# Three PSUM banks for the spread decay of a selective scan, with its matmul queued one tile ahead

## The chip, the cores and the metric

The kernel runs on one Trainium2 chip, on eight cores that do not exchange data: two cores work on each of the four batch rows, and each of them computes the whole sequence up to the attention, and then its own half of the rows. The metric is device time in microseconds of the slowest core. Before the change it is 1067.68 us, the median of three runs (1066.74 to 1090.06).

## The reference

Input x has 4 rows of 1024 tokens with 512 channels. One layer of two blocks is computed, each on a layer norm of its input:

```
u   = rmsnorm(layernorm(x)) * norm1                      (the block's input)
z, x', B, C, dt_raw = split(u @ in_proj_w.T)             (512, 128, 128, 512, 128)
dt  = softplus(dt_raw @ dt_proj_w.T + dt_proj_b)         (512 channels)
h_t = exp(dt_t * A) * h_{t-1} + dt_t * x'_t * B_t        (16 groups x 32 channels x 32 states)
y_t = sum over states of h_t * C_t
y   = (y + x' * D) * silu(z);  r = layernorm(x) + y @ out_proj_w.T
r   = r + (silu(n @ gate.T) * (n @ up.T)) @ down.T,  n = rmsnorm(r) * norm2
x   = x + r
x   = x + attention(layernorm(x))                        (16 heads, causal, then Wp)
```

What matters here is the recurrence of h: 512 channels by 32 states are 16384 independent scans over 1024 tokens. Nothing of the numbers changes with the change: products, sums and their order in each output are the same.

## The kernel before, in words

The first stage (`stage12`) holds the change. A tile of the scan is 128 of those scans (4 channels by 32 states) over 512 tokens. The tokens have two halves (`UP = 2`), each half has four blocks (`NC`), and each block has `TILES = 32` tiles, so a half has `HALF_TILES = 128` tiles and the loop runs over 256. The tile's number is `w`, its number within the half is `i`, and `GROUP = 4` tiles form a group.

What each tile needs, by engine:

- PE spreads dt over the 128 lanes with a matmul against a 0/1 matrix (`spread_dt`, L885, into `dt_ps`), and dt times x' likewise (`spread_dtx`, L899, into `dtx_ps`). Both have two banks. Once for each group it sums h times C over the states (`sum_group`, L907, four times two matmuls in the plain float32 form, into the y bank).
- ACT makes the decay, exp(A * dt), in place in the dt bank (L580).
- DVE multiplies the spread dtx by B into `dtxB` (L700, the function `spread_b`), and runs the scan of the tile before (L717), which reads the decay from the dt bank and writes one of eight places of `h`. In the second half the multiply of each tile with `w % 4 == 3` is POOL's instead (`pooled`, L401); ACT copies its dtx out of PSUM (L589).
- POOL multiplies h by C into one of eight places of `hc` (L430).

Each engine has one program in a fixed order, written out by hand, and engines meet only in semaphores. At tile `w` DVE runs the multiply of `w`, the scan of `w-1`, and then its side work. ACT runs the exponential of `w`, possibly a copy for a tile of POOL's, and then its side work. POOL waits at each fourth tile until a sum has freed four places of `hc`; then it runs the multiply of its own tile `w+3`, and then L430 of `w`. PE at step `w` of its loop issues in this order: `spread_dt(w)`, which waits for the scan of `w-2` because it writes the same bank; the `spread_dtx` listed in `SPREADS[w]`, mostly that of `w+1`, each of which waits until the bank's reader two places back in that order is done; at `w % 4 == 1` the `sum_group` of two groups back; then side work.

The side work is placed by tile numbers. In the first half (`t == 0`) it is the projections of the input (`product`, three matmuls of 512 columns a tile: L36, L37, L38, into the two banks of `o_ps`, read by ACT's `bring` or by `tail_dt_raw`), first for this half's tokens, at tiles 1 to 30 and 35, then for the next half's from tile 44 on; the softplus for dt; and at tiles 36, 38, 40 and 42 (`TURN_AT`, `TURN_STEP`) the transposes of the next half's rows u (`turn`, L852), which ACT (`head_u`, L457) and DVE (`tail_u`, L667) read as the head and the tail of a split. In the second half (`first_half(i)`) it is the gate and out-projection of the first half's tokens (products at tiles 28 to 43), with a Silu of z at tile 17 (L513), a square root at tile 49 (L526), the scaled rows turned back into channels by transposes (L935) at the tiles of `BACK_AT`, read by ACT one tile later and by DVE three tiles later (L770), and from tile 64 on the products of eight sets of gate and up weights, one set in eight tiles (L36 to L38), with a Silu (L550), POOL's weight tails (L442), and the product of gate and up on DVE (L776) and its tail (L780).

Where the profile has `s_softplus`, `s_x_rows`, `s_staged` or `in_w_head`, that is the name of the buffer, which later work has taken over. PSUM has eight banks: `uy_ps` has one for u's transposes and one for y, `o_ps`, `dt_ps` and `dtx_ps` have two each. In the beginning, before the scans, u's four transposes take turns in the two banks of `uy_ps`; for the next half all four use its first bank, each waiting for the tail of the one before. The back transposes go to o_ps 0, o_ps 1 and the u bank in turn.

Of the kernel before, what the change touches and what calls it, by code (L numbers as in the profile page):

```python
# [12 lines left out]
P = 128  # L13
# [9 lines left out]
TT = 512  # L23
# [17 lines left out]
def stage12(nc, d, persist):  # L41
# [45 lines left out]
    BACK_AT = (57, 58, 59, 61)  # L87
# [27 lines left out]
    with ExitStack() as ctx:  # L115
# [63 lines left out]
        uy_ps = ps("uy_ps", [P, 2, TT])  # L179
        y_ps = uy_ps[:, 1, :]  # L180
        o_ps = ps("o_ps", [P, 2, TT])
        dt_ps = ps("dt_ps", [P, 2, TT])
        dtx_ps = ps("dtx_ps", [P, 2, TT])
        back_bank = lambda c: o_ps[:, c % 3, :] if c % 3 < 2 else uy_ps[:, 0, :]
        u_bank = lambda t, s: uy_ps[:, 0 if t else s % 2, :]
# [30 lines left out]
        def decay(w):  # L216
            return dt_ps[:, w % 2]
# [15 lines left out]
        with nc.Block() as block:  # L233
# [212 lines left out]
            def _(act):  # L446
# [4 lines left out]
                def head_u(t, s):  # L451
                    n = NS * t + s
                    act.wait_ge(turned, n + 1)
                    if t and s == 0:

                        act.wait_ge(out_ready, NOUT * t)
                    nc.scalar.activation(u_head[:, :, P * s:P * (s + 1)], u_bank(t, s).rearrange("p (c t) -> p c t", c=NC),  # L457
                                         ACT.Copy).then_inc(u_head_done, 1)
# [118 lines left out]
                for w in range(UP * HALF_TILES):  # L577
                    t, i = divmod(w, HALF_TILES)
                    act.wait_ge(dt_ready, w + 1)
                    nc.scalar.activation(decay(w), dt_ps[:, w % 2], ACT.Exp, scale=negA[:, i:i + 1]).then_inc(exp_done, 1)  # L580
# [16 lines left out]
                    if t == 0:  # L597
                        if i in (NORM_AT + 6, NORM_AT + 9):
                            root(1, (i - NORM_AT - 6) // 3)
                        s, j = divmod(i - TURN_AT, TURN_STEP)  # L600
                        if j == 0 and 0 <= s < NS:
                            head_u(1, s)
                        for half, name in AT:
                            if i == AT[half, name] + 1:
                                bring(half, name)
                        for half, m in SOFTS:
                            after = i - AT[half, f"dt{m}"]
                            if after == SOFT_EXP:
                                soft_exp(half, m)
                            if after == SOFT_LN:  # L610
                                soft_ln(half, m)
                            if after == SOFT_INV:
                                soft_inv(half, m)
                            if after == SOFT_HEADS:
                                part_heads(half, m)
                    else:
                        first_half(i)
# [4 lines left out]
            def _(dve):  # L622
# [41 lines left out]
                def tail_u(t, s):  # L664
                    cols = slice(P * s, P * (s + 1))
                    dve.wait_ge(u_head_done, NS * t + s + 1)
                    nc.vector.tensor_tensor(u_tail[:, :, cols], u_bank(t, s).rearrange("p (c t) -> p c t", c=NC),  # L667
# [176 lines left out]
            def _(pe):  # L844
                def turn(t, s):
                    n = NS * t + s
                    pe.wait_ge(normed, NORM_STEPS * t + 12 + s)
                    if t or s >= 2:

                        pe.wait_ge(u_tail_done, n if t else n - 1)  # L850
                    for c in range(NC):
                        last = nc.tensor.transpose(u_bank(t, s)[:, P * c:P * (c + 1)], xb[:, s, P * c:P * (c + 1)], ident[:, :])  # L852
# [28 lines left out]
                def spread_dt(w):  # L881
                    u, half, sel = place_of(w)
                    if w >= 2:
                        pe.wait_ge(scanned, w - 1)
                    nc.tensor.matmul(dt_ps[:, w % 2], spread[:, sel], dt_in[:, u, half, :], start=True, stop=True).then_inc(dt_ready, 1)  # L885
# [25 lines left out]
                def first_half(i):  # L911
# [16 lines left out]
                    if i in BACK_AT:  # L928
# [3 lines left out]
                        if c >= 3:  # L932
                            pe.wait_ge(u_tail_done, NS * UP + c - 2)
# [28 lines left out]
                spread_dtx(0)  # L962
                for w in range(UP * HALF_TILES):
                    t, i = divmod(w, HALF_TILES)
                    spread_dt(w)
                    for v in SPREADS[w]:
                        spread_dtx(v)
                    if w >= 2 * GROUP and w % GROUP == 1:
# [1299 lines left out]
```

## Time and profile before

| | us |
|---|---|
| median of three runs | 1067.68 |
| the profiled execution | 1071.33 |
| span of its slowest core (core 7) | 1069.6 |
| spans of the other cores | 1052.8 to 1065.9 |
| busy in the span: PE / DVE / ACT / POOL | 806.4 / 768.6 / 462.6 / 603.2 |
| L717, scans, 256 | 161.8 + 154.6 |
| L700, multiplies of DVE, 224 | 149.8 |
| L430, multiplies of POOL, 256 | 336.3 |
| L580, exponentials, 256 | 168.4 |
| L885 and L899, spreads, 2 x 256 | 141.6 + 119.3 |

The table is of one profiled execution, and all its numbers belong to the slowest core. The busy time of an engine is the time in which it ran something; its idle time has a releaser, the instruction on another engine whose end let it go on. The scans run from 68 us to 627 us. The chain of work that ended last, as the page has it, goes back from the last instruction to a queue of DMA issues near 897 us, and so does not tell what bounds the scan stage; that has to be read from the waits and the order of the instructions in the stage. "issue" as releaser stands for an idle time that the view could not put down to an event it recorded.

### The profile page before, as it was taken

What the parts mean: (1) busy time and instruction counts of PE and PEld (TensorE: products, weight loads), DVE (VectorE), ACT (ScalarE), POOL (GpSimd) and SP (SyncE); (2) the same over time, 40 slices, a digit from 0 to 9 for tenths busy, and PEclk for the clock granted to TensorE, in tenths of its full rate; (3) what the DMA queues carried; (4) which work ended last, traced back from release to release, by engine and by line L of the source; (5) the groups of instructions that cost most, each with busy time, mean ns of one, the idle gap of its engine ahead of it and who ended that gap; (6) DMA issues with size and microseconds to landing.
All of it is one profiled execution on the core that took longest, in us unless ns stands there. A gap on an engine that the chain in (4) does not pass through costs nothing. (4 is left out here: it accounts for less than half of the span.)

```text
span 1069.6 us, 10408 instructions; the slowest of 8 cores (1052.8 to 1069.6 us)
## 1 busy us (share of the span) xinstructions
PE 806.4 (75%) x3420; PEld 484.2 (45%) x3420; DVE 768.6 (72%) x937; ACT 462.6 (43%) x742; POOL 603.2 (56%) x413
## 2 busy tenths in 40 slices
PE   1548757778866776877888847979789994399698
PEld 1424334334422223433444425867668783255355
DVE  5259999999999979988889846174655513466854
ACT  4334754554643453466565634233234210134252
POOL 3027567667767767788898945232322754044553
PEclk9868987868956656968899977999999997679699
DMA  6351633254172361410510028332331336917001
GB/s 169 118 109 49 159 83 82 82 111 111 53 148 80 63 163 39 99 50 24 144 40 30 1 70 291 93 89 89 118 112 46 131 135 179 217 37 189 21 1 40
DMA packets 75269, 103.34 MB, mean 97 GB/s; under 512 B 7376, under 2 KB 34256, under 8 KB 75216
## 3 DMA queue, kind: packets, MB, share of 16 engines
q1 hardware_dynamic: 75216, 102.68, 36.3%
q8 instruction: 27, 0.44, 0.2%
q14 instruction: 26, 0.21, 0.1%
HBM read 72.18 MB, written 28.31 MB: 94 GB/s over the span
## 5 line engine op out<-in xcount | busy, mean ns | idle before, releaser
L430 POOL TENSOR_TENSOR s_hc<-s_h,s_C_in 128x512 f32<-128x512 f32 x256 | 336.3, 1331 | 169.2 <-DVE s_h L717 88.8
L580 ACT ACTIVATE s_dt_ps<-s_dt_ps,s_negA 128x512 f32<-128x512 f32 x256 | 168.4, 662 | 267.6 <-PE s_dt_ps L885 267.2
L885 PE MATMUL s_dt_ps<-s_dt_in,s_spread 128*128 128x512 f32 x256 | 141.6, 557 | 115.0 <-DVE s_h L717 113.7
L717 DVE TENSOR_TENSOR_SCAN s_h<-s_dt_ps,s_carry,s_dtxB 128x512 f32<-128x512 f32 x128 | 161.8, 1271 | 28.0 <-issue 27.9
L700 DVE TENSOR_TENSOR s_dtxB<-s_dtx_ps,s_B_in 128x512 f32<-128x512 f32 x224 | 149.8, 669 | 29.6 <-PE s_dtx_ps L899 29.0
L885 PEld LDWEIGHTS s_dt_ps<-s_dt_in,s_spread 128*128 128x128 f32 x256 | 57.0, 223 | 220.9 <-DVE s_h L717 198.4
L717 DVE TENSOR_TENSOR_SCAN s_h<-s_dt_ps,s_dtxB 128x512 f32<-128x512 f32 x128 | 154.6, 1208 | 0.2 <-DVE s_dtxB L700 0.2
L899 PE MATMUL s_dtx_ps<-s_dtx_in,s_spread 128*128 128x512 f32 x256 | 119.3, 487 | 36.6 <-DMA s_B_in<-B_s 24.1
L1283 POOL TENSOR_TENSOR s_w_tail<-s_raw,s_w_head 128x1536 fp32r<-128x1536 f32 (+1 forms) x20 | 58.9, 2952 | 126.6 <-ACT s_w_head L1172 108.4
L907 PE MATMUL s_uy_ps<-s_hc,s_gather 128*32 128x512 f32 x512 | 92.1, 800 | 3.3 <-POOL s_hc L430 3.3
L1930 POOL TENSOR_TENSOR s_row_sum<-s_row_sum,s_prob 128x1536 f32<-128x1536 f32 (+1 forms) x12 | 46.4, 3870 | 79.1 <-PE s_y_ps L2101 66.8
L899 PEld LDWEIGHTS s_dtx_ps<-s_dtx_in,s_spread 128*128 128x128 f32 x256 | 59.6, 233 | 53.3 <-issue 24.5
L1985 DVE TENSOR_REDUCE s_mx<-s_s_ps 128x1 f32<-128x512 f32 (+1 forms) x80 | 45.5, 595 | 30.9 <-PE s_s_ps L2065 25.0
L36 PE MATMUL s_o_ps<-x_head,in_w_head 128*128 128x512 f32 x136 | 61.8, 454 | 4.8 <-DVE s_dt_w_tail L792 3.8
L37 PE MATMUL s_o_ps<-x_tail,in_w_head 128*128 128x512 f32 x136 | 56.9, 418 | 0.0
L401 POOL TENSOR_TENSOR s_dtxB<-s_x_repeated,s_B_in 128x512 f32<-128x512 f32 x32 | 41.5, 1296 | 27.3 <-PE s_uy_ps L907 19.3
L36 PE MATMUL s_gu_ps<-x_head,s_w_head 128*128 128x512 f32 x112 | 46.7, 417 | 13.2 <-ACT s_gate_up_squares L1249 9.0
L2085 PE MATMUL s_e_ps<-s_q_stack,s_k_stack 98*128 98x512 f32 (+3 forms) x128 | 46.6, 427 | 12.8 <-DMA s_q_stack<-s_nm_t 12.8
L38 PE MATMUL s_o_ps<-x_head,in_w_tail 128*128 128x512 f32 x136 | 55.7, 410 | 0.0
L2062 PE MATMUL s_s_ps<-s_k_stack,s_q_stack 96*128 96x512 f32 (+1 forms) x80 | 40.0, 534 | 16.6 <-DMA s_k_stack<-k_s 13.6
L36 PE MATMUL s_acc_ps<-s_w_head,in_w_head 128*128 128x512 f32 x88 | 36.6, 416 | 14.5 <-POOL s_w_tail L1283 13.8
L36 PEld LDWEIGHTS s_o_ps<-x_head,in_w_head 128*128 128x128 f32 x136 | 27.9, 205 | 41.7 <-issue 30.8
(328 smaller groups left out, 1590.6 us busy)
## 6 DMA issues: line engine op xcount, KB each, us to landing
s_C_in<-C_s SPq DMA_DIRECT2D x32, 256.0 KB, 7.1
s_k_stack<-k_s SPq DMA_DIRECT2D x9, 512.0 KB, 14.8
dt_s<-s_parts SPq DMA_DIRECT2D x32, 128.0 KB, 2.4
dtx_s<-s_parts SPq DMA_DIRECT2D x32, 128.0 KB, 2.5
s_dt_in<-dt_s SPq DMA_DIRECT2D x8, 512.0 KB, 6.1
s_dtx_in<-dtx_s SPq DMA_DIRECT2D x8, 512.0 KB, 7.0
k_s<-s_k_out SPq DMA_DIRECT2D x8, 512.0 KB, 2.8
s_raw<-down_w SPq DMA_DIRECT2D x15, 256.0 KB, 4.5
```

Source lines behind the costliest of these rows:

```text
L36: nc.tensor.matmul(out, w_head, x_head, start=first, stop=False)
L37: nc.tensor.matmul(out, w_head, x_tail, start=False, stop=False)
L38: return nc.tensor.matmul(out, w_tail, x_head, start=False, stop=last)
L430: nc.gpsimd.tensor_tensor(hc[:, w % 8], h[:, w % 8], C_in[:, it % 2, v % 4], ALU.mult).then_inc(multiplied, 1)
L580: nc.scalar.activation(decay(w), dt_ps[:, w % 2], ACT.Exp, scale=negA[:, i:i + 1]).then_inc(exp_done, 1)
L700: nc.vector.tensor_tensor(dtxB[:, w % BRING], dtx_ps[:, POSITION[w] % 2], B_in[:, it % 2], ALU.mult).then_inc(b_done, 1)
L717: nc.vector.tensor_tensor_scan(h[:, w % 8], decay(w), dtxB[:, w % BRING], start, ALU.mult, ALU.add).then_inc(scanned, 1)
L885: nc.tensor.matmul(dt_ps[:, w % 2], spread[:, sel], dt_in[:, u, half, :], start=True, stop=True).then_inc(dt_ready, 1)
L899: nc.tensor.matmul(dtx_ps[:, n % 2], spread[:, sel], dtx_in[:, u, half, :], start=True, stop=True).then_inc(dtx_ready, 1)
L907: last = nc.tensor.matmul(y_ps[STATE * r:STATE * (r + 1), :], gather[:, q], hc[:, (GROUP * g + r) % 8], start=q == 0, stop=q == TILES // G ...
L1283: nc.gpsimd.tensor_tensor(tail, source, head.bitcast(F32), ALU.subtract).then_inc(w_ready, 1)
L2085: nc.tensor.matmul(e_ps[:, hh, cols], k_st[0:QK + 2, it, hh, P * blk:P * (blk + 1)], q_st[0:QK + 2, it, hh, first_query(blk):OWN], start=T ...
```

## The change

`dt_ps` gets a third bank, and the decay of tile `w` lies in bank `w % 3`. `spread_dt(w)` waits for the scan of `w-3`, and PE issues it at the end of step `w-1`'s spreads instead of at the start of step `w`: behind the `spread_dtx` of that step and ahead of its `sum_group` and side work. The bank comes from `uy_ps`, which shrinks to `y_ps`: u's transposes now use the two banks of `o_ps` in turn, for both halves. For that, in the next half's `turn` the first two wait until the projections before them are read out, and the third and fourth for the tail two places back; ACT's `bring` is moved ahead of its `head_u` in a tile. The back transposes have only the two banks of `o_ps`, so the third waits for the tail of the first, and `BACK_AT` moves the last two by one tile each.

```
-    BACK_AT = (57, 58, 59, 61)
+    BACK_AT = (57, 58, 60, 62)
-        uy_ps = ps("uy_ps", [P, 2, TT])
-        y_ps = uy_ps[:, 1, :]
+        y_ps = ps("y_ps", [P, TT])[:, :]
-        dt_ps = ps("dt_ps", [P, 2, TT])
+        dt_ps = ps("dt_ps", [P, 3, TT])
-        back_bank = lambda c: o_ps[:, c % 3, :] if c % 3 < 2 else uy_ps[:, 0, :]
-        u_bank = lambda t, s: uy_ps[:, 0 if t else s % 2, :]
+        back_bank = lambda c: o_ps[:, c % 2, :]
+        u_bank = lambda s: o_ps[:, s % 2, :]
...
         def decay(w):
-            return dt_ps[:, w % 2]
+            return dt_ps[:, w % 3]
...
+                        for half, name in AT:
+                            if i == AT[half, name] + 1:
+                                bring(half, name)
                         s, j = divmod(i - TURN_AT, TURN_STEP)
                         if j == 0 and 0 <= s < NS:
                             head_u(1, s)
-                        for half, name in AT:
-                            if i == AT[half, name] + 1:
-                                bring(half, name)
...
                 def turn(t, s):
-                    if t or s >= 2:
-                        pe.wait_ge(u_tail_done, n if t else n - 1)
+                    if s >= 2:
+                        pe.wait_ge(u_tail_done, n - 1)
+                    elif t:
+                        pe.wait_ge(o_free[s], len(range(s, NOUT, 2)))
...
                 def spread_dt(w):
-                    if w >= 2:
-                        pe.wait_ge(scanned, w - 1)
-                    nc.tensor.matmul(dt_ps[:, w % 2], ...).then_inc(dt_ready, 1)
+                    if w >= 3:
+                        pe.wait_ge(scanned, w - 2)
+                    nc.tensor.matmul(decay(w), ...).then_inc(dt_ready, 1)
...
-                        if c >= 3:
-                            pe.wait_ge(u_tail_done, NS * UP + c - 2)
+                        if c >= 2:
+                            pe.wait_ge(u_tail_done, NS * UP + c - 1)
...
                 spread_dtx(0)
+                spread_dt(0)
                 for w in range(UP * HALF_TILES):
-                    spread_dt(w)
                     for v in SPREADS[w]:
                         spread_dtx(v)
+                    if w + 1 < UP * HALF_TILES:
+                        spread_dt(w + 1)
                     if w >= 2 * GROUP and w % GROUP == 1:
                         sum_group(w // GROUP - 2)
```

## Rows read from the trace of the kernel before

**Rows 1.** Windows view by stage: length, PE, PEld, DVE, ACT, POOL busy, PEclk, DMA, GB/s.

```profile
66.00:355.00 289.00, 215.76 (x755) 109.65 (x755) 278.44 (x330) 150.72 (x253) 193.51 (x149) 0.80 0.39 92
355.00:482.00 127.00, 95.86 (x299) 41.66 (x298) 115.06 (x127) 64.02 (x104) 96.91 (x75) 0.70 0.36 87
482.00:629.00 147.00, 119.53 (x477) 61.50 (x480) 128.52 (x141) 90.25 (x134) 130.63 (x103) 0.94 0.16 43
```

**Rows 2.** Waits view of DVE, windows 68:354, 354:488, 488:630: total us, times, longest.

```profile
DVE s_dtxB L700 <- PE s_dtx_ps L899: 8.8, 9, 1.9
...
DVE s_h L717 <- issue: 11.5, 7, 5.0
...
DVE s_h L717 <- issue: 16.4, 11, 1.9
```

**Rows 3.** Timeline of PE and DVE, 214 to 219: start, length, instruction, [idle before].

```profile
214.53 0.79 PE L885 MATMUL s_dt_ps<-s_dt_in,s_spread 128*128 128x512 f32 x1 [0.98 <-DVE s_h L717]
...
215.68 1.94 PE L907 MATMUL s_uy_ps<-s_hc,s_gather 128*32 128x512 f32 x8
...
218.80 0.69 DVE L700 TENSOR_TENSOR s_dtxB<-s_dtx_ps,s_B_in 128x512 f32<-128x512 f32 x1 [0.91 <-PE s_dtx_ps L899]
```

**Rows 4.** Timeline of DVE, the three longest gaps of that kind.

```profile
194.01 0.69 DVE L700 TENSOR_TENSOR s_dtxB<-s_dtx_ps,s_B_in 128x512 f32<-128x512 f32 x1 [1.87 <-PE s_dtx_ps L899]
...
230.22 0.69 DVE L700 TENSOR_TENSOR s_dtxB<-s_dtx_ps,s_B_in 128x512 f32<-128x512 f32 x1 [1.54 <-PE s_dtx_ps L899]
...
248.65 0.69 DVE L700 TENSOR_TENSOR s_dtxB<-s_dtx_ps,s_B_in 128x512 f32<-128x512 f32 x1 [1.39 <-PE s_dtx_ps L899]
```

**Rows 5.** Timeline of PE, ACT and DVE, 468 to 473.

```profile
468.81 1.94 PE L907 MATMUL s_uy_ps<-s_hc,s_gather 128*32 128x512 f32 x8
...
470.68 1.32 PE L885 MATMUL s_dt_ps<-s_dt_in,s_spread 128*128 128x512 f32 x2
...
471.51 0.66 ACT L580 ACTIVATE s_dt_ps<-s_dt_ps,s_negA 128x512 f32<-128x512 f32 x1 [1.72 <-PE s_dt_ps L885]
...
472.26 1.28 DVE L717 TENSOR_TENSOR_SCAN s_h<-s_dt_ps,s_carry,s_dtxB 128x512 f32<-128x512 f32 x1 [1.11 <-issue]
```

**Rows 6.** Timeline of ACT and DVE, 390 to 395.

```profile
390.27 1.91 ACT L513 ACTIVATE s_x_rows<-s_x_rows 128x2048 f32<-128x2048 f32 x1 [1.70 <-DMA s_x_rows<-z_s]
...
394.24 1.28 DVE L717 TENSOR_TENSOR_SCAN s_h<-s_dt_ps,s_carry,s_dtxB 128x512 f32<-128x512 f32 x1 [4.98 <-issue]
```

**Rows 7.** Windows view, cut at starts of L430 on POOL, eight tiles apart but the second.

```profile
502.05:520.59 18.54, 14.95 (x57) 7.60 (x57) 16.14 (x18) 10.77 (x16) 14.94 (x13) 0.91 0.71 179
...
520.59:619.85 99.26, 83.89 (x337) 44.13 (x337) 88.33 (x98) 63.88 (x94) 92.56 (x73) 0.97 0.09 25
...
603.52:619.85 16.33, 13.54 (x57) 7.21 (x57) 14.64 (x17) 9.95 (x14) 15.45 (x13) 1.00 0.00 0
...
619.85:628.84 8.99, 5.72 (x29) 2.50 (x29) 6.61 (x8) 5.70 (x7) 7.55 (x6) 1.00 0.00 1
```

**Rows 8.** Timeline of POOL, ACT and DVE, 553 to 559.

```profile
553.32 1.29 POOL L430 TENSOR_TENSOR s_hc<-s_h,s_C_in 128x512 f32<-128x512 f32 x1 [0.74 <-DVE s_h L717]
...
554.56 2.52 POOL L442 TENSOR_TENSOR in_w_tail<-s_softplus,in_w_head 128x512 fp32r<-128x512 f32 x2
...
557.04 1.29 POOL L401 TENSOR_TENSOR s_dtxB<-s_x_repeated,s_B_in 128x512 f32<-128x512 f32 x1
...
557.72 1.24 ACT L580 ACTIVATE s_dt_ps<-s_dt_ps,s_negA 128x512 f32<-128x512 f32 x2
...
558.47 1.28 DVE L717 TENSOR_TENSOR_SCAN s_h<-s_dt_ps,s_carry,s_dtxB 128x512 f32<-128x512 f32 x1 [1.68 <-issue]
```

**Rows 9.** Timeline of PE, DVE and POOL at tile 64 of the second half.

```profile
492.52 0.79 PE L36 MATMUL s_o_ps<-x_head,in_w_head 128*128 128x512 f32 x1 [1.04 <-DVE x_tail L770]
...
495.06 0.69 DVE L700 TENSOR_TENSOR s_dtxB<-s_dtx_ps,s_B_in 128x512 f32<-128x512 f32 x1 [0.81 <-PE s_dtx_ps L899]
...
497.06 1.29 POOL L401 TENSOR_TENSOR s_dtxB<-s_x_repeated,s_B_in 128x512 f32<-128x512 f32 x1 [3.72 <-issue]
```

More of the change, by code:

```diff
@@ L456, in head_u @@
                         act.wait_ge(out_ready, NOUT * t)
-                    nc.scalar.activation(u_head[:, :, P * s:P * (s + 1)], u_bank(t, s).rearrange("p (c t) -> p c t", c=NC),
+                    nc.scalar.activation(u_head[:, :, P * s:P * (s + 1)], u_bank(s).rearrange("p (c t) -> p c t", c=NC),
                                          ACT.Copy).then_inc(u_head_done, 1)
@@ L579, in _ @@
                     act.wait_ge(dt_ready, w + 1)
-                    nc.scalar.activation(decay(w), dt_ps[:, w % 2], ACT.Exp, scale=negA[:, i:i + 1]).then_inc(exp_done, 1)
+                    nc.scalar.activation(decay(w), decay(w), ACT.Exp, scale=negA[:, i:i + 1]).then_inc(exp_done, 1)
                     for v in SPREADS[w]:
@@ L666, in tail_u @@
                     dve.wait_ge(u_head_done, NS * t + s + 1)
-                    nc.vector.tensor_tensor(u_tail[:, :, cols], u_bank(t, s).rearrange("p (c t) -> p c t", c=NC),
+                    nc.vector.tensor_tensor(u_tail[:, :, cols], u_bank(s).rearrange("p (c t) -> p c t", c=NC),
                                             u_head[:, :, cols].bitcast(F32), ALU.subtract).then_inc(u_tail_done, 1)
@@ L847, in turn @@
                     pe.wait_ge(normed, NORM_STEPS * t + 12 + s)
-                    if t or s >= 2:
-                        pe.wait_ge(u_tail_done, n if t else n - 1)
+                    if s >= 2:
+                        pe.wait_ge(u_tail_done, n - 1)
+                    elif t:
+                        pe.wait_ge(o_free[s], len(range(s, NOUT, 2)))
                     for c in range(NC):
-                        last = nc.tensor.transpose(u_bank(t, s)[:, P * c:P * (c + 1)], xb[:, s, P * c:P * (c + 1)], ident[:, :])
+                        last = nc.tensor.transpose(u_bank(s)[:, P * c:P * (c + 1)], xb[:, s, P * c:P * (c + 1)], ident[:, :])
                     last.then_inc(turned, 1)
@@ L882, in spread_dt @@
                     u, half, sel = place_of(w)
-                    if w >= 2:
-                        pe.wait_ge(scanned, w - 1)
-                    nc.tensor.matmul(dt_ps[:, w % 2], spread[:, sel], dt_in[:, u, half, :], start=True, stop=True).then_inc(dt_ready, 1)
+                    if w >= 3:
+                        pe.wait_ge(scanned, w - 2)
+                    nc.tensor.matmul(decay(w), spread[:, sel], dt_in[:, u, half, :], start=True, stop=True).then_inc(dt_ready, 1)
                 def spread_dtx(w):
```

## The prediction

> **What bounds the kernel now.** I read the windows view by stage first. The change lies wholly inside the scan stage, about 66 to 629 us of the slowest core's span. There DVE is busy 522.0 of 563 us, POOL 421.1, PE 431.2, with PE's granted clock between 0.70 and 0.94 [rows 1]. So DVE's order of instructions sets the stage's length, and only DVE's idle time can be won back by a change that takes no work from DVE. The stages behind it start after a block end and touch nothing of this change; I let them move as a whole.
>
> Next come the waits of DVE, in three stretches. In the first half of the tokens nine waits for the spread dtx (L700) make 8.8 us. In the second half the scan L717 waits seven times for 11.5 us before 488, and eleven times for 16.4 us behind it; these are given as "issue" [rows 2]. Then the timelines around single gaps. All 18 scan gaps but one of 0.3 us stand at the tile whose number is 2 modulo 4, which is one tile behind `sum_group`. In the first half PE starts the dt spread at 214.53, then a dtx spread, then the group's sum of 1.94 us, then again dt and dtx, and DVE waits 0.91 us for that last one [rows 3]. In the second half the sum at 468.81 holds up the dt spread until 470.68, the exponential starts at 471.51, and the scan begins 0.09 us after its end [rows 5]. So dt's and dtx's matmuls stand behind other work in PE's queue, not behind a lack of PE time.
>
> **The change, part by part.** No instruction is added or taken away: the 512 spread matmuls, the transposes and all DMAs stay. What moves is the place of L885 and the banks.
>
> Order on PE. At loop step w the queue was dt(w), dtx(w+1), sum, product; now it is dtx(w+1), dt(w+1), sum, product. The wait for the scan at step w is for the same scan (w-2), so PE's block is released no sooner, but behind it dt(w+1) is out before the sum and product of step w. Before, it came after them. What stands in front of the wait is now dtx(w+1), which waits only for the multiply of w-1.
>
> First half. Between the release and the dtx spread that is late, there were dt, dtx, sum, product, dt, dtx; there are now dt, sum, product, dtx. Two spreads leave the path. By starts the first two took 215.68-214.53 = 1.15 us after an idle PE [rows 3]; 512 columns at 2.4 GHz would make two of them 0.43. I take 0.87, nearer the row. Six of the nine gaps are 0.91 or less and go. The other three are 1.87, 1.54 and 1.39 [rows 4]; they keep 4.8 - 3x0.87 = 2.2. So 8.8 - 2.2 = **6.6 us** come back.
>
> Second half, before tile 64. The exponential of tile 4k+2 can start right behind the release, at 468.81 less one spread instead of 471.51, 2 us and more before it is wanted. All gaps of that kind go, also the one behind the square root, whose two table loads now start one tile sooner. One does not: the 4.98 us before 394.24. There ACT waits 1.70 us for z from DRAM, then runs Silu for 1.91 us and loads a table, all ahead of the exponential [rows 6]. z's load is set off by the y of the half before; nothing here moves it. DVE merely arrives sooner, so a gap like that of 1.11 us [rows 5] won between the two is lost again. Left: 11.5 - 4.98 - 1.11 = **5.4 us**.
>
> Around tile 64. BACK_AT goes from (57, 58, 59, 61) to (57, 58, 60, 62), so the last tail of x is made by DVE at tile 65 instead of 64, and PE's first product of the set waits for it one DVE tile longer (a scan and a multiply, about 1.8 us by starts). That PE wait exists already: released at 492.52, DVE gets its dtx at 495.06, and POOL has been idle 3.72 us when it goes on at 497.06 [rows 9]. Behind the waiting PE stand now dtx(66), the sum that POOL waits for, and dtx(68). Bounds: DVE's two gaps there, 0.81 and the 1.9 that is the longest of the eleven [rows 2], could go as elsewhere (2.7 won), or the full 1.8 could come on top. I take the middle, nothing won, since PE's queue behind the wait is shorter by a spread but starts later; POOL resumes 1.8 us later than now.
>
> The sets, tile 67 on: here is the limit. Per eight tiles DVE does 14.64 us and POOL 15.45 in a period of 16.33 [rows 7]. The cycle can be followed: POOL waits 0.74 us for a scan, multiplies, makes two weight tails (2.52 us), and then the multiply for a tile of its own (L401), which ends at 558.33; the scan at 558.47 starts just behind it, and just behind the exponential, which two table loads have held up to 557.72 [rows 8]. The waiting scan is the one before POOL's tile, so with the exponential early DVE gains one scan and then meets POOL: `spread_b` for tile w+3 stands in POOL's queue before L430 of tile w, so DVE can never be more than three tiles ahead. The period falls to POOL's own work, not to DVE's 14.6. Over 520.59 to 619.85, six stretches, that is 99.26 less POOL's busy time [rows 7], 6.7 us. In the stretch before, DVE's work is the longer, 18.54-16.14 = 2.4, less 0.9 for POOL's late start: 1.5. The end brings 8.99-7.55 = 1.4 [rows 7]. Together **9.6 us**, where DVE's own gaps would give 16.4.
>
> u's transposes. They now take the projections' banks, so PE waits at tile 36 for ACT to read dt3 out (two activations the size of an exponential, 0.66). Before, there was no such wait. Behind it stand a sum and dtx(39). From below it costs 0, as DVE shows no gap there now; from above both activations, 1.3. I take 0.5, since exponential and read-out both start sooner. In the back transposes the third waits for DVE's first tail at the same tile: dtx(61) and dt(61) are out already, cost 0, under cover of the scan in between.
>
> **Sum**: 6.6 + 5.4 + 9.6 - 0.5 = 21.1 us. The profiled execution took 1071.33 us (span 1069.6), 3.7 above the median of 1067.68; against its own time it gives 1050.2, against the median 1046.6. I predict **1047 us**.
>
> **The clock.** PE's granted clock is 0.80 of full in the first half and 0.70 in the middle [rows 1]; at the lower level (1.2 GHz) a group's sum takes 1.94 us. The sum above leaves the clock as it is.
> The Trainium skill ("TensorE: Matmul & The Clock Gate", section "A second HAM failure mode: psum-queue depth-cycling") says that a kernel which cycles through PSUM banks leaves TensorE many short idles, and that the clock then swings between its two levels. By it a third bank is no help to the clock, and the slower rival below would be the result. The trace does show both levels in this loop, with two banks.
>
> **Rivals.**
> - *POOL does not cap.* Its multiplies have slack that the modelled spans hide, or tile 64 costs nothing. For it: POOL is idle 0.9 us of each 16.33. Against: the cycle above closes. Then all of DVE's gaps but the DRAM-bound 6.1 go: 36.7 - 6.1 = 30.6: 1037 us. Chance 0.15.
> - *Half is given back.* dtx now stands in front of dt, and in the second half it waits for DVE's multiply of tile 4k or for ACT's copy, so dt(w+1) starts up to a multiply (0.69) later than the scan allows; the late banks at 36 and 64 cost their upper ends, and POOL goes on waiting for sums. Then only the first two terms and a little remain, 6.6 + 5.4 - 1.4, about 10 us: 1057 us. Chance 0.27. That the third bank does nothing by itself, since PE's block waits for the same scan as before, belongs here: the gain is then that of the order alone.
> - *Slower: PE becomes the bound.* With products in the loop four tiles need 4x5 spread and product matmuls of 0.43 us (512 columns at 1.2 GHz) and a sum of 1.94, 10.5 us, against 7.2 for DVE (four scans and multiplies by starts); at 2.4 GHz half of it. There are about 20 such groups in the first half. Each that falls to the lower level as a whole costs 3.3 us, so from about 6 more the gain is gone, and 9 more give 1076 us. For it: 0.70 to 0.80 granted now, and gaps of DVE that come just with the slow sums. Against: the same matmuls in a shorter time make PE denser. Chance 0.08.
> - The forecast: 0.50.
>
> **Numbers.** About 2% is what a measurement of this kernel tells from no change, here 21.4 us. The forecast case spreads over 16 to 26 us won and so lies half on either side; with the first rival, faster by over 2% gets 0.40, the slow rival gives 0.03 beyond 2%, the rest is 0.57. The range runs from 1036 (first rival) to 1061 (a little worse than the second), and leaves out the slow case and the far ends.
>
> **What would show it.** Right: no scan gap of 1.0 to 1.9 us ended by an exponential after tile 67, but gaps of 0.7 to 1.0 once in eight tiles in front of POOL's tile; POOL's stretches of 15.4 to 15.6 us; a gap of about 6 us at the Silu of z; DVE's gaps for dtx in the first half under 2.5 us in all; the scan stage some 21 us shorter. Wrong: scan gaps left at 2 modulo 4 (the order does not help), stretches of 14.6 (POOL was no cap), a granted clock under 0.75 in 66 to 355 (the slow rival), or a saving that the stages behind the scans give back.

## The result and the profile after

The changed kernel takes **1058.63 us** (median of 7 runs, 1054.59 to 1065.91) against 1069.13 for the kernel before in the same series (7 runs): ratio 0.9897, 95% interval 0.9869 to 0.9925, some 11 us. In a second series on another occasion it is 0.9852 [0.9825, 0.9879], some 16 us. The ratios, here and below, leave out the executions in which the cores of one die were granted a lower clock; the medians in us hold them too. The forecast was 21.1 us: right in sign and inside the range, but the gain was between half and three quarters of what it said.

Where the time went is read from the stage of the scans, from the start of the first scan to the start of the last in the profiled execution of each kernel, as the mean of its eight cores:

| us | first half | second half | stage | rest of the span |
|---|---|---|---|---|
| before | 284.8 | 270.1 | 554.9 | 438.1 |
| after | 276.8 | 261.1 | 537.9 | 440.6 |
| after, second series | 277.1 | 262.8 | 539.9 | 439.1 |

(The rest is what follows the last scan; the first scan starts at 66 us in all.) So the stage became 15.0 to 17.0 us shorter. The rest came out 1.0 to 2.5 us longer; over all the kernels below it lies between 436.1 and 443.2 us, so no effect of the change on it is shown. The mean span of the eight cores fell by 14.4 us in the second series; the metric, which is the slowest core, moves somewhat less evenly.

The stage can be cut finer, at the starts of the same scans in both kernels, and each piece of it parted into DVE's busy and idle time. Tile numbers are those within the second half (its tiles 61, 69 and 117 are `w` = 189, 197 and 245). Means of the eight cores, in us, as differences from the kernel before; of two numbers the second is of the second series:

| stretch | won in length | DVE's idle time less | DVE's busy time more |
|---|---|---|---|
| first half | 8.0 / 7.7 | 6.6 / 6.6 | -1.4 / -1.2 |
| second half to tile 61 | 8.2 / 7.1 | 6.6 / 5.6 | -1.6 / -1.5 |
| tiles 61 to 69 | -0.9 / -0.8 | -0.9 / -0.8 | 0 / 0 |
| tiles 69 to 117, six sets | 1.0 / 0.3 | 7.0 / 6.9 | 6.0 / 6.6 |
| tile 117 to the last | 0.7 / 0.7 | 1.7 / 1.7 | 1.0 / 1.0 |
| stage | 17.0 / 15.0 | 21.0 / 20.0 | 4.0 / 5.0 |

DVE has the same 937 instructions in after as before. Its idle time fell by nearly the 21.1 us of the forecast, but among the sets its busy time rose by almost as much as its idle time fell, and six sets take 99.8 us where they took 100.8. Core 0, whose sets are near the mean, shows it in one line each, from the scan of tile 69 to that of tile 117 (windows view: length, PE, PEld, DVE, ACT, POOL busy, PEclk, DMA, GB/s), before and after:

```profile
500.01:600.24 100.23, 82.54 (x335) 43.30 (x333) 90.08 (x100) 64.47 (x97) 92.29 (x73) 0.97 0.24 58
...
479.17:579.29 100.12, 80.04 (x332) 47.61 (x334) 95.54 (x99) 65.42 (x97) 91.86 (x73) 0.92 0.22 58
```

The idle side first. The waits view of DVE on core 7, the core of the rows of before, in the windows 68:342, 343:476, 476:493 and 493:609 (total us, times, longest):

```profile
DVE s_dtxB L699 <- PE s_dtx_ps L899: 2.0, 4, 0.7
...
DVE s_h L716 <- issue: 6.9, 2, 6.1
DVE s_dtxB L699 <- issue: 0.7, 1, 0.7
...
DVE s_dtxB L699 <- PE s_dtx_ps L899: 3.8, 2, 2.2
...
DVE s_h L716 <- issue: 5.0, 6, 1.0
```

Against [rows 2] the 8.8 us of the first half are 2.0, the 11.5 before tile 64 are 7.6 of which the Silu of z holds 6.1, and the sets have 5.0, where 16.4 less the 1.9 of the scan of tile 66 stood. But around tile 64 there is more than before. The timeline of DVE and PE on core 7 of after, at the Silu of z and around tile 66:

```profile
383.53 1.28 DVE L716 TENSOR_TENSOR_SCAN s_h<-s_dt_ps,s_carry,s_dtxB 128x512 f32<-128x512 f32 x1 [6.13 <-issue]
...
477.95 0.79 PE L36 MATMUL s_o_ps<-x_head,in_w_head 128*128 128x512 f32 x1 [2.87 <-DVE x_tail L769]
...
480.06 0.69 DVE L699 TENSOR_TENSOR s_dtxB<-s_dtx_ps,s_B_in 128x512 f32<-128x512 f32 x1 [2.17 <-PE s_dtx_ps L899]
484.74 0.69 DVE L699 TENSOR_TENSOR s_dtxB<-s_dtx_ps,s_B_in 128x512 f32<-128x512 f32 x1 [1.62 <-PE s_dtx_ps L899]
```

PE's first product of the set waits 2.87 us for the last tail of x, where it waited 1.04 before ([rows 9]), and the dtx spreads stand behind it. DVE's gaps there make 4.0 us in all (with one of 0.2 at 491.00); 0.81 [rows 9] and 1.9 [rows 2] made 2.7.

Now the busy side. The view of one line, DVE's tail of gate*up (L780 before, L779 after), core 7: count, then shortest, median and longest in ns. Before:

```profile
L780 DVE TENSOR_TENSOR in_w_tail<-s_softplus,in_w_head x8: 692/994/1769, 517.0 to 628.7; 128x512 fp32r<-128x512 f32 x8
```

And after:

```profile
L779 DVE TENSOR_TENSOR in_w_tail<-s_softplus,in_w_head x8: 729/1346/3462, 499.3 to 609.9; 128x512 fp32r<-128x512 f32 x8
```

It is the same instruction on the same operands. Its eight executions sum to 7.3 to 9.0 us a core before (mean 8.0), to 12.8 to 18.6 after (mean 15.3), and to 10.3 to 18.8 in the second series (mean 15.9). That is 7 to 8 us of DVE's time on the path, which the forecast did not have, and it is all of the busy time that came among the sets (6.1 and 6.7 us of it lie between tiles 69 and 117). What holds it up is seen at its longest execution, on the timeline of DVE, PE and POOL, core 7 of after:

```profile
543.56 1.28 POOL L400 TENSOR_TENSOR s_dtxB<-s_x_repeated,s_B_in 128x512 f32<-128x512 f32 x1
...
544.80 3.72 POOL L429 TENSOR_TENSOR s_hc<-s_h,s_C_in 128x512 f32<-128x512 f32 x3
545.61 3.46 DVE L779 TENSOR_TENSOR in_w_tail<-s_softplus,in_w_head 128x512 fp32r<-128x512 f32 x1
549.00 0.68 DVE L699 TENSOR_TENSOR s_dtxB<-s_dtx_ps,s_B_in 128x512 f32<-128x512 f32 x1
...
549.73 0.80 PE L899 MATMUL s_dtx_ps<-s_dtx_in,s_spread 128*128 128x512 f32 x1 [3.95 <-DVE s_dtxB L699]
...
550.95 1.28 POOL L429 TENSOR_TENSOR s_hc<-s_h,s_C_in 128x512 f32<-128x512 f32 x1 [2.42 <-DVE s_h L716]
```

POOL runs three multiplies one behind the other, from 544.80 to 548.52. The tail starts at 545.61 and ends at 549.07, 0.55 us after the last of them, when POOL has run out of ready work. PE's next spread waits 3.95 us for DVE, and then POOL itself waits 2.42 us for the scan that DVE could not start.

The other tails end the same way. All 64 of after (eight on each of eight cores) end 0.54 to 0.59 us after the end of one of POOL's multiplies, wherever in one they started. 42 of them end between two multiplies, and the second of these then takes 1.71 to 1.75 us, where the others in such a row take 1.25 to 1.31. 17 get no such turn until three multiplies are through, and take 3.0 to 3.9 us; before the change there is none of that kind (6 of 64 take 1.75 to 1.80, the rest 0.69 to 1.05).

A stretch with a short tail shows what it would have been: the windows view of core 7 of after, cut as [rows 7] (length; PE, PEld, DVE, ACT, POOL busy; PEclk):

```profile
506.57:521.94 15.37, 12.47 (x51) 6.71 (x50) 14.65 (x16) 10.76 (x16) 15.37 (x14) 0.89 0.36 60
521.94:537.32 15.38, 13.77 (x64) 8.80 (x63) 14.65 (x16) 11.09 (x17) 15.38 (x13) 1.00 0.12 34
537.32:554.50 17.18, 11.86 (x46) 6.24 (x45) 17.12 (x16) 9.74 (x15) 14.76 (x13) 0.81 0.11 32
```

The first two are the forecast's stretches of 15.4, with POOL busy without a pause; the third has the 3.46 us tail, and DVE is the bound of it, at 17.12 us busy. Such clean stretches are rare, and core 7 is a lucky core: cut at the scans of tile 69 and each eighth behind it, only 6 of the 48 stretches of after are under 15.7 us (5 of 48 in the second series), all on cores 6 and 7; on the other six cores none is under 15.9.

The Trainium skill ("SBUF — State Buffer", section "Who interferes with whom") says that a DVE instruction with two SBUF inputs contends with a GpSimd instruction that reads SBUF, because its second input comes through a read port that the two share. By that rule the tail, whose two inputs both lie in SBUF, is held up by POOL's multiplies, and an input in PSUM would free it. The experiments take away one side and then the other.

### The profile page after: what moved, and what is told of

Same layout as the page of the kernel before. It is cut to its first block and busy times, and to the rows that moved or that the text cites. A ratio compares the mean times of both kernels' runs of the same rounds, so it can differ in the third digit from the quotient of the medians.

```text
span 1052.8 us, 10408 instructions; the slowest of 8 cores (1033.4 to 1052.8 us)
## 1 busy us (share of the span) xinstructions
PE 793.3 (75%) x3420; PEld 485.0 (46%) x3420; DVE 774.0 (74%) x937; ACT 465.8 (44%) x742; POOL 602.4 (57%) x413
## 5 line engine op out<-in xcount | busy, mean ns | idle before, releaser
L429 POOL TENSOR_TENSOR s_hc<-s_h,s_C_in 128x512 f32<-128x512 f32 x256 | 336.1, 1331 | 160.9 <-DVE s_h L716 92.3
L899 PE MATMUL s_dtx_ps<-s_dtx_in,s_spread 128*128 128x512 f32 x256 | 123.8, 501 | 108.9 <-DVE s_dtxB L699 84.8
L885 PE MATMUL s_dt_ps<-s_dt_in,s_spread 128*128 128x512 f32 x256 | 130.3, 509 | 38.3 <-DVE s_h L716 38.0
L899 PEld LDWEIGHTS s_dtx_ps<-s_dtx_in,s_spread 128*128 128x128 f32 x256 | 56.7, 222 | 164.0 <-DVE s_dtxB L699 129.9
L907 PE MATMUL s_y_ps<-s_hc,s_gather 128*32 128x512 f32 x512 | 88.3, 770 | 2.9 <-POOL s_hc L429 2.9
```

The costliest lines, as they stand in the source:

```text
L429: nc.gpsimd.tensor_tensor(hc[:, w % 8], h[:, w % 8], C_in[:, it % 2, v % 4], ALU.mult).then_inc(multiplied, 1)
L885: nc.tensor.matmul(decay(w), spread[:, sel], dt_in[:, u, half, :], start=True, stop=True).then_inc(dt_ready, 1)
L899: nc.tensor.matmul(dtx_ps[:, n % 2], spread[:, sel], dtx_in[:, u, half, :], start=True, stop=True).then_inc(dtx_ready, 1)
L907: last = nc.tensor.matmul(y_ps[STATE * r:STATE * (r + 1), :], gather[:, q], hc[:, (GROUP * g + r) % 8], start=q == 0, stop=q == TILES // G ...
```

## The experiments

Each kernel was compared with the kernel before, run beside it on the same chip. Experiments 1, 6, 7 and 8 are of one series; 2, 4, 5 and the first run of three edits in 9 are of another, which also holds the changed kernel (experiment 4); 3 and the rest of 9 are of a third. Across series the ratios are compared. Stages and their pieces are again means of eight cores in one profiled execution.

**1. The tail's input in PSUM, in the changed kernel.** The product of gate and up stays in PSUM, so that the tail has one SBUF input. PE's second bank is then free only when the tail has read it.

```
-  nc.scalar.activation(persist["gu_head"][:, n, :], gu, ...
+  nc.scalar.activation(persist["gu_head"][:, n, :], o_ps[:, 1, :], ...
...
-  nc.vector.tensor_tensor(gu, gu, o_ps[:, 1, :], ALU.mult)
+  nc.vector.tensor_tensor(o_ps[:, 1, :], gu, o_ps[:, 1, :], ALU.mult)
...
-  nc.vector.tensor_tensor(persist["gu_tail"][:, n, :], gu, ...
+  nc.vector.tensor_tensor(persist["gu_tail"][:, n, :], o_ps[:, 1, :], ...
...
-  pe.wait_ge(hidden, SET_STEPS * (n - 1) + 1 + bank)
+  pe.wait_ge(hidden, SET_STEPS * (n - 1) + (SET_STEPS if bank else 1))
```

> The changed kernel, but the product of gate and up lies in PSUM (in o_ps 1, in place) instead of SBUF, so DVE's tail of it (eight times, one per set) has one SBUF input instead of two; the results are the same numbers. Theory of the port: in the changed kernel this tail is held up because POOL now works without a pause; its eight executions take 12.8 to 16.7 us on four cores against 7.3 to 8.5 before. Then each takes about 0.7 us here, DVE's second half gets 6 to 9 us shorter than the changed kernel's 256 to 264 us, and the time is 6 to 8 us below it (a ratio to the kernel before of 0.982 to 0.985). Rival, POOL's own queue is the cap whatever DVE does: the tails get short, but the gap before POOL's tile grows by the same amount, and the time stays within 2 us of the changed kernel.

Measured: 1041.45 us, ratio 0.9770 [0.9745, 0.9795]. The stage is 528.1 us, 277.1 and 251.0 by half: 10 to 12 us less than after, all of it in the second half. That is more than the 6 to 9 us expected, and so is the gain in time, 9 to 14 us by the ratios where 6 to 8 were expected. The line's view and the windows view, core 7:

```profile
L779 DVE TENSOR_TENSOR in_w_tail<-s_o_ps,in_w_head x8: 660/666/691, 498.5 to 599.1; 128x512 fp32r<-128x512 f32 x8
...
505.27:520.30 15.03, 12.49 (x57) 7.43 (x57) 14.29 (x17) 10.85 (x17) 15.03 (x13) 1.00 0.36 71
...
505.27:595.35 90.08, 74.82 (x340) 44.36 (x343) 86.36 (x97) 64.14 (x95) 89.76 (x73) 1.00 0.13 33
```

Every tail now takes 0.66 to 0.69 us, on every core (5.3 to 5.4 us for eight). Six stretches take 90.08 us with POOL busy in 89.76 of them: POOL's own work is the period, as the forecast had it, and nothing disturbs it. It is so on every core: the six sets from tile 69 to tile 117 take 90.2 to 90.3 us on each of the eight, where after has 96.5 to 101.5.

**2. The same edit in the kernel before.**

> The kernel before, with the product of gate and up left in PSUM, so that DVE's tail of it has one input in SBUF instead of two. Theory: the two-input tail costs much only where GpSimd has no pause; in the old kernel GpSimd pauses while it waits (0.7 to 2.5 us per tile), and the eight tails sum to about 8 us per core against some 5 us undisturbed, so the edit wins 1 to 4 us: 1065 to 1068 us. Rival: the PSUM operand is worth its 17 us by itself, whatever the order of the dt matmul; then this kernel falls to about 1051 us.

Measured: 1064.89 us, ratio 0.9964 [0.9937, 0.9991]; stage 550.5 us, 4.4 less (the tails themselves 2.6 less, 5.4 us a core). The rival falls: the operand in PSUM is worth 4 us in the old order, and 10 to 12 in the new. Taken with experiment 1 it says what the change is worth when the tail is out of the way: 22.4 us of the stage (550.5 to 528.1), and in time 0.9964 to 0.9770, 20.7 of 1069 us, or 23.2 with the 0.9747 of its second series (below); the intervals of the ratios allow some 4 to 6 us to either side.

**3. The changed kernel with its two-input tail, and less work for POOL.** Among the sets POOL gives up half of its own tiles to DVE; ACT's copies for these tiles go with them.

```
-  pooled = lambda w: HALF_TILES <= w < TILES_ALL and w % 4 == LEAD
+  pooled = lambda w: HALF_TILES <= w < TILES_ALL and w % 4 == LEAD and (w < HALF_TILES + 60 or w % 8 == LEAD)
```

> The changed kernel with its two-input tail as it is, and GpSimd giving up half of its pooled tiles among the sets, so that it pauses there again. Theory: the tail is slow because GpSimd's two-input work leaves it no gap; with pauses its eight executions fall from 15 to 17 us per core to 8 to 11, and the time to 1044 to 1049 us. Rival: the tail is slowed by something that came with the new order but is not GpSimd (the transfers, ScalarE's writes, PE's reads of the same rows); then the sum stays at 13 to 17 us, and the time at 1050 to 1057 us.

Measured: 1049.38 us, ratio 0.9783 [0.9723, 0.9843]; second half 254.0 us, against 261.1 and 262.8 for after. The tails' view, the windows and POOL's waits in 490:600, core 7:

```profile
L779 DVE TENSOR_TENSOR in_w_tail<-s_softplus,in_w_head x8: 693/964/1015, 500.2 to 602.0; 128x512 fp32r<-128x512 f32 x8
...
487.00:602.00 115.00, 96.71 (x423) 54.13 (x421) 114.30 (x131) 77.45 (x110) 106.95 (x83) 1.00 0.22 51
...
POOL s_hc L429 <- DVE s_h L716: 6.8, 11, 0.7
```

The sum of the tails falls to 7.5 to 9.1 us a core, the level of the kernel before, though all else of the new order stands. The time, 1049.38, lies at the edge of what theory and rival allow; the sum of the tails decides, and it is the theory's. DVE does more here, one multiply of 0.67 us in eight tiles, and still the stage is shorter. Experiments 1 and 3 take away one side each of the pair, the SBUF input and part of POOL's work, and each takes the excess away. ACT's halved copies are not told apart from POOL's halved multiplies by experiment 3, but that each of the 64 tails of after ends just behind a multiply of POOL, and lengthens the next one if it gets in between, says that it is POOL that holds the tail up.

That it comes of POOL's lack of pauses is not shown. POOL is idle 7.5 us of the 99.8 of six sets in after, hardly less than the 8.5 of 100.8 before, and before the change too most tails (50 of 64) have another multiply of POOL right behind the one that they wait for. What the traces do show is that the place of the start has moved: before the change, 58 of 64 tails start 0.8 us or more into a multiply of POOL, in this experiment 59 of 64 do, and but for a few (four take 2.3 to 2.5 us) they are soon through; in after only 16 of 64 do, and the others start anywhere in one.

**4. The changed kernel again.**

> The changed kernel again, unaltered, so that it stands in the same series as the three beside it and so that its scan stage is seen a second time. If DVE's tail of gate*up is held up by GpSimd's pauseless work as a matter of course, its eight executions per core sum to 12 to 17 us again (7.3 to 8.5 before) and the time is 1055 to 1062 us. If that was a chance of one execution, they sum to under 10 us and the time falls below 1050 us.

Measured: 1052.80 us, ratio 0.9852 [0.9825, 0.9879]; tails 10.3 to 18.8 us a core. The time is below the range expected and the tails spread more than expected on both sides, but their mean, 15.9 us, says that the long tails are the rule. How many of the eight are long differs from core to core, and with it the length of the six sets (94.8 us on the core with 10.3 us of tails, 100.7 to 102.1 on the others).

**5. The stretch around tile 64.** The last copy back stands one step earlier.

```
-  BACK_AT = (57, 58, 60, 62)
+  BACK_AT = (57, 58, 60, 61)
```

> The changed kernel with the last of the four places at which the copies back of u's transposes are put one step earlier (61 instead of 62). It measures the stretch around tile 64, which the forecast took as won by nothing: there the scan waited 2.17 and 1.6 us at tiles 66 and 68, and GpSimd 4.5 us. Theory: the last copy back comes late and everything behind it in that stretch with it; the two waits fall to under 1.5 us together, and the time by 1 to 3 us against the changed kernel. Rival: the stretch is bound by something else (PE's transposes or DVE's own copies), the waits stay as long and only move, and the time is the same within 1 us.

Measured: 1054.24 us, ratio 0.9876 [0.9853, 0.9900]. In time it is not told from after in the same series (0.9852), where 1 to 3 us were expected. In the stage it is: the second half is 259.0 us, 3.8 less than the changed kernel beside it and 2.1 less than the first profile of it. The piece from tile 61 to 69 takes 15.0 us, 3.0 less than in after, and all waits of DVE for dtx spreads by PE in the second half are 0.4 us on core 7, the longest 0.2, where 2.17 and 1.62 stood.

**6. The third bank alone.** Three banks as in the change, but the dt spread back at the head of its step.

```
-                spread_dt(0)
                 for w in range(UP * HALF_TILES):
+                    spread_dt(w)
                     for v in SPREADS[w]:
                         spread_dtx(v)
-                    if w + 1 < UP * HALF_TILES:
-                        spread_dt(w + 1)
```

> The changed kernel with the dt spread put back to the start of PE's step, ahead of dtx: three banks, the old order. Theory that the order on PE makes the gain (as predicted): the dt spread of tile 4k+2 stands behind the group's sum again, PE starts each step one tile sooner though; the scan gaps shrink by 1.8 us, which is all of the 1.0 to 1.7 us ones, so it comes within 3 us of the changed kernel. Rival, the bank alone is worth nothing without the order: as slow as the kernel before. Second rival: better than the changed kernel by 3 us or more, because sum and products too are released one tile sooner, so that POOL never waits for a sum and dtx is never late.

Measured: 1058.79 us, ratio 0.9933 [0.9902, 0.9964]; halves 275.5 and 267.4. Waits of DVE on core 7, windows 66:340 and 340:608:

```profile
DVE s_dtxB L699 <- PE s_dtx_ps L899: 0.5, 1, 0.5
...
DVE s_h L716 <- issue: 24.2, 20, 4.1
DVE s_dtxB L699 <- PE s_dtx_ps L899: 2.6, 1, 2.6
```

In the first half the bank alone does all that the change does, and slightly more, and in the second half to tile 61 nearly all (124.7 us, against 131.5 before and 123.2 to 124.4 after). From there on it does nothing: the six sets take 101.5 us with DVE idle for 11.1 of them, as before the change (100.8 and 11.1), where after has 4.1 of idle time. The order is needed there, and there alone. The long tails come with the order too: here they sum to 8.6 us a core, hardly more than the 8.0 before. Against experiment 8, which has the moved transposes without the bank, the bank is worth 9.8 us of the first half and 5.6 of the second; the order on top of it is worth 3.1 to 5.0 of the stage. The expectation was off: the kernel is 4 to 9 us slower than the changed one by the ratios, not within 3, and twenty gaps stay. Not run was this kernel with the PSUM tail of experiment 1, which would say what the order is worth once the tail is out of its way.

**7. The order alone, with two banks.** The dt spread of `w+1` at step `w` then waits for the scan of `w-1`.

> The changed kernel with only two dt banks: dt of the next tile is queued ahead of the sum and must wait for the scan of w-1. Theory that the third bank is needed for the order: PE stands still one tile longer at each step with sum and product behind it, dtx comes about 2 us late in the groups with products and a sum, and the time is 15 to 60 us above the kernel before. Rival, the order alone is what pays: within 3 us of the changed kernel.

Measured: 1091.52 us, ratio 1.0251 [1.0215, 1.0287]; halves 306.7 and 270.5, of which the moved transposes (experiment 8) have 285.3 and 273.0. DVE's waits in 68:373, and PE at one such place, core 7:

```profile
DVE s_dtxB L699 <- PE s_dtx_ps L899: 34.4, 31, 3.0
...
196.48 0.80 PE L885 MATMUL s_dt_ps<-s_dt_in,s_spread 128*128 128x512 f32 x1 [3.13 <-DVE s_h L716]
```

PE stands 3.13 us for a scan with products, sum and the next dtx behind it, and DVE then waits for that dtx, 31 times in the first half. The order needs the bank.

**8. The transposes' banks alone**, without third bank and order (the edits of `uy_ps`, `u_bank`, `back_bank`, `turn`, `BACK_AT` in the kernel before).

> The kernel before with nothing but the new banks of the transposes and the new BACK_AT (two dt banks, old order). Price of that part alone: 0.5 us at tile 36 and 1.8 us around tile 64 of the second half by the prediction, so 1 to 3 us slower than before, with the gap of DVE at tile 66 near 2.6 us instead of 0.8. Rival, the part is free: no gap grows and the time is the same.

Measured: 1073.61 us, ratio 1.0063 [1.0035, 1.0091]; halves 285.3 and 273.0. This is the price of the bank: 0.5 us in the first half, 2.9 in the second (2.4 of them from tile 61 to 69), where core 7 shows it in one place. The gap is as expected; the time, some 7 us longer by the ratio (4 to 10), is more than the 1 to 3 expected and than the 3.4 of the stage:

```profile
490.94 0.69 DVE L699 TENSOR_TENSOR s_dtxB<-s_dtx_ps,s_B_in 128x512 f32<-128x512 f32 x1 [2.59 <-PE s_dtx_ps L899]
```

**9. A better version.** Experiments 1 and 5 together, then with 3 on top, and experiment 1 again, all on one chip.

> The changed kernel with the product of gate and up left in PSUM, a second time, so that the two kernels beside it are compared with it on one chip. Expected as before: 1038 to 1045 us, DVE's eight tails at 5.3 to 5.4 us per core together.

> The PSUM tail and the last copy back one step earlier, GpSimd's share of tiles unaltered. With the two-input tail this step of the copy shortened the two waits after tile 66 and 68 (2.17 and 1.6 us before it, 1.4 us at most after it) but not the time beyond its spread. Theory: the stretch behind it is held by GpSimd, which catches up whatever DVE wins there, so 0 to 3 us against the PSUM tail alone: 1038 to 1042 us. Rival: the shorter waits pass through in full, 1036 to 1038 us.

> The three edits together a second time. Theory: with half of the pooled tiles given up DVE is never idle among the sets and pays 0.67 us for each tile that it takes over (about eight of them, 5 us), against gaps of 0.72 us that it fills (about eight); so it equals the kernel without the lighter GpSimd within 2 us. Rival: GpSimd's cap was the dearer one, and the time is 3 us or more below it.

Measured, in that order: 1044.72 us, ratio 0.9747 [0.9696, 0.9799]; 1039.69, 0.9701 [0.9657, 0.9746]; 1042.01, 0.9695 [0.9628, 0.9762]. The combination of three had run once before:

> The changed kernel with three edits: the product of gate and up left in PSUM, the last copy back one step earlier, and among the tiles of the sets GpSimd gives up half of its pooled tiles to DVE. It asks whether GpSimd is the cap of the period there once the tail is short: with the PSUM tail alone the period was 15.03 us with DVE waiting 0.72 us once in each. If GpSimd is the cap, the DVE gaps of 0.72 us go and the period is DVE's own, at 14.3 us plus what DVE takes over; the gain is at most 0.7 us a period over eight, less the added DVE work. Theory: 1036 to 1041 us, the same as with the PSUM tail alone or up to 4 us below. Rival: DVE's added work is more than the gaps that it fills, and the time is 1043 to 1050 us.

Measured: 1038.95 us, ratio 0.9741 [0.9691, 0.9790]. The stage is 527.9 us with the PSUM tail, 524.7 with the earlier copy added, and 525.9 and 526.7 with the lighter POOL on top. So the earlier copy passes through in full there (3.2 us of the stage; in time the intervals overlap). The time of the second kernel lies where the theory put it, but it is the rival's mechanism that the stage shows: POOL does not catch up behind the copy. Further, lightening POOL is no gain once the tail is out of its way: the gaps of 0.72 us are filled with multiplies of about the same length. **The PSUM tail with the earlier copy is the version to keep: 3.0% below the kernel before, and none of the others is told apart below it.** In time it is not told from the PSUM tail alone either.

## Why the prediction was off, point by point

| step of the sum | forecast | measured length | measured idle time of DVE |
|---|---|---|---|
| first half, with u's transposes | 6.6 - 0.5 | 8.0 / 7.7 | 6.6 / 6.6 |
| second half before tile 64 | 5.4 | 8.2 / 7.1 | 6.6 / 5.6 |
| around tile 64 | 0 | -0.9 / -0.8 | -0.9 / -0.8 |
| the sets, tile 67 on | 9.6 | 1.6 / 1.0 | 8.6 / 8.6 |
| stage | 21.1 | 17.0 / 15.0 | 21.0 / 20.0 |

The measured columns are the means of eight cores given above, cut at tiles 61 and 69. Core 7, from which the forecast was worked out, is kinder than the mean to the sets: from the scan of tile 69 on it won 3.6 us, with 8.8 us of idle time gone and 5.2 of busy time come (its tails grew from 8.2 to 13.2).

**The step that failed** is "The sets, tile 67 on". Its idle time was right: 8.6 us went, where 9.6 were forecast. On core 7 the gaps of 1.0 to 1.9 us behind the exponential went, and gaps of 0.72 to 1.05 us stand in front of POOL's tile. But only 1.0 to 1.6 us of length came of it. The sum took DVE's work per stretch as given, 14.64 us of [rows 7], and let POOL be busy in every moment of the period. Neither held. DVE's work in six sets rose by 6.0 to 6.6 us, its tails by 6.1 to 6.7, and POOL was busy 92.3 of 99.8 us: the stretch that is POOL's own work and nothing else is seen in 6 of 48 cases. The forecast named an engine that would become the cap and did not ask whether the work of the others would still take as long beside it. The sign was there to be read, if not the size: L780's times from 0.69 to 1.77 us on one shape in the trace of before say that something outside it holds it up.

**Around tile 64** the middle of the bounds was taken, and the place went towards the bad end. The waiting PE is released by the tail of the last copy, and two of DVE's multiplies stand behind it (2.17 and 1.62 us on core 7). Experiment 8 gives 2.4 us from tile 61 to 69, beyond the upper bound of 1.8; one step less for the copy wins 3.0 to 3.4 there (experiments 5 and 9).

**Before tile 64** core 7 has less than the term, 3.9 us of the waits: the gap at the Silu of z came out at 6.13 us, as the 4.98 + 1.11 that the forecast left standing, but two gaps of 0.70 and 0.73 us, at 413.21 and 450.91, stood where it had left none. On the mean of the cores idle time gave 6.6 and 5.6 us, about what was forecast, and 1.5 to 1.6 us more came from shorter busy time. No run shows where that comes from, nor the 1.2 to 1.4 us of the same kind in the first half; that these make up for part of what the sets lost is luck.

**The mechanism up to tile 64** was wrong, though the sizes were near. In the first half 2.0 us of waits for dtx are left on core 7, against 2.2 forecast. But the prediction wrote that the third bank does nothing by itself, since PE waits for the same scan, and put the gain down to two spreads that leave the path and to the exponential that starts sooner. Experiment 6 has the old order and wins 9.3 us in the first half, and 6.8 from there to tile 61; experiment 7 has the new order and loses 22 in the first half. It was the bank: with the spread at its old place the wait is for the scan of `w-3`, one tile further back. Only behind tile 64 does the order do what the prediction said of it.

**Sizes together.** With the tail's SBUF input taken away on both sides, the same change is worth 22.4 us of the stage and 20.7 to 23.2 of the time. That is near the forecast's 21.1, but by luck: it is a sum in which the loss around tile 64 is made up by a first half that gave more and by periods of 15.03 us, not 15.4.

**The rivals.** POOL does cap once the tail is short (experiment 1: busy 89.76 of 90.08 us); in the changed kernel it does so only in the few clean stretches. The slow rival did not come: granted clock 0.82 in the first half of core 7, where [rows 1] had 0.80, and the mean over the cores 0.856 against 0.847; in the stretches above it is 0.81 to 1.00, and 1.00 with the PSUM tail, where PE is not stopped by DVE. A third bank came, and the granted clock did not fall; by the rule of the Trainium skill that the prediction cites ("TensorE: Matmul & The Clock Gate", section "A second HAM failure mode: psum-queue depth-cycling") it might have, and the trace does not bear that out here. Of the middle rival the late banks and POOL's waits for a sum are there (core 7: 2.8 us once), and its 10 us are near the 11 of the first series, but not for its reasons: the waits in front of tile 61 went as in the forecast.

## What to carry to other kernels

When a gain is forecast from idle time, ask whether the busy time will stay: here one DVE instruction with two inputs in SBUF, beside POOL's multiplies, took back most of what the sets had won. A spread of times on one shape in the trace before (0.69 to 1.77 us) is the sign, and keeping one operand in PSUM was the cure. Look at all cores before a size is taken from one: on core 7 six sets won 4.5 us, on the mean of the cores 1.0. And a change made of several parts is to be taken apart on the chip: here the bank, the order and the place of a copy each paid or cost in a different stretch, and with the moved transposes in all three, the bank alone was worth 12.0 us of the stage, the order alone cost 22.3, and together they saved 15.0 to 17.0.

## What the runs showed of the hardware

- A DVE tensor-tensor of 128x512 with both inputs in SBUF takes 0.69 us at its shortest and up to 3.46 us on core 7 of after (3.90 on core 2) beside three POOL multiplies in a row: it can lose more than one turn. With one input in PSUM it takes 0.66 to 0.69 us each time, 64 times in 64 (eight cores of experiment 1).
- The Trainium skill ("SBUF — State Buffer", section "Who interferes with whom") says that DVE and GpSimd hold the shared port pair as an exclusive lock and that the other fully blocks. The trace agrees for the pair seen here: each of the 64 tails of after ended 0.54 to 0.59 us after the end of a POOL multiply (0.55 at 549.07), and a multiply in front of which a tail had got its turn took 1.71 to 1.75 us in place of 1.25 to 1.31. That it can wait through several of POOL's instructions, and not to the end of the one under way, is what the row at 545.61 adds. What decides whether DVE gets its turn between two of POOL's instructions is open; the tails of after range from 0.73 to 3.46 us on core 7.
- POOL pays as well. At 514.05 four of its multiplies took 5.45 us with a tail of 1.03 us among them, at 507.83 four took 5.02 without.
